# Two-layer graph network on a dense adjacency: rows and columns dealt anew, whole groups loaded in four transfers and turned at once

## The edit

Rows and columns are dealt to the blocks in another order, so that the 16 strips (32 rows each) of a group lie 64 rows apart in `adj`, where before four of them lay 512 rows apart in each of four steps. So a group can be loaded in pieces of 1, 2 or 4 steps: the very first group in pieces of one step, row blocks 0, 1 and 9 to 15 of the first pass in pieces of two, row blocks 2 to 8 and all of the second pass in one piece. A piece is four transfers (one for each partition quarter) and one turn. The groups of one column block now load the whole 256 columns of their pair (2 MB in place of 1 MB) and turn the half that they use. The loads of x for the first group stand ahead of (one column block) and behind the group, those of later groups behind it as before. The sums are put in the order of rows by the copy out of PSUM. At the end, the copy of a column of x for the last row block stands ahead of GpSimd's work on the row block before, and VectorE's last layer norm has a buffer of its own, that of `part`.

```diff
 class Group:
+        size = 1 if n == 0 else 4 if second or 2 <= r <= UPPER_TO else 2
+        self.pieces = [(a, a + size) for a in range(0, 4, size)]
...
-        for t in range(UT):
-            at = max(at, g.first - (FAR_AHEAD if far else TURN_AHEAD) + t * len(g.cols))
-            chunk_at.setdefault(at, []).append((g, t))
+        for a, b in g.pieces:
+            at = max(at, g.first - (FAR_AHEAD if far else TURN_AHEAD) + a * len(g.cols))
+            turn_at.setdefault(at, []).append((g, a, b))
...
-    a_chunks = adj.rearrange("(S w b t i) (C q k) -> S b t C q i w k",
-                             w=4, b=4, t=UT, i=Q, q=4, k=B)
+    a_tiles = adj.rearrange("(S s b i) (C q k) -> S b C q i s k",
+                            s=STRIPS, b=PAIR, i=Q, q=4, k=PAIR * P)
...
         def load_half(queue, g, half):
...
-            for t in range(UT):
+            tile = a_tiles[g.r // 2, g.r % 2, g.cols[0] // 2]
+            strips = room(g).rearrange("p (s k) -> p s k", s=STRIPS)
+            for a, b in g.pieces:
                 for q in (2 * half, 2 * half + 1):
-                    dst = buffer[q * Q:(q + 1) * Q, t * 4 * wide_k:(t + 1) * 4 * wide_k]
-                    src = a_chunks[g.r // 4, g.r % 4, t, g.cols[0] // 4, q]
-                    queue.dma_start(dst.rearrange("p (w k) -> p w k", w=4),
-                                    src[:, :, at:at + wide_k]).then_inc(chunk_loaded[k][t], 16)
+                    queue.dma_start(strips[q * Q:(q + 1) * Q, 4 * a:4 * b], tile[q, :, 4 * a:4 * b]
+                                    ).then_inc(piece_loaded[k][a], 16)
+        def load_group(queue, g, half):
+            cols = g.cols if g.job == 0 else ()
+            if g.n == 0:
+                load_x(queue, cols[0], half)
+            load_half(queue, g, half)
+            for c in cols[g.n == 0:]:
+                load_x(queue, c, half)
...
-            def turn(g, t):
-                size = Q * g.units * 4
-                dve.wait_ge(chunk_loaded[place[g.n]][t], landed[g.n])
-                chunk = room(g)[:, t * size:(t + 1) * size]
-                nc.vector.transpose(chunk, chunk).then_inc(turned, 1)
+            def turn(g, a, b):
+                dve.wait_ge(piece_loaded[place[g.n]][a], landed[g.n, a])
+                size = STRIPS // 4 * PAIR * P
+                piece = room(g)[:, a * size:b * size]
+                if len(g.cols) == 1:
+                    piece = piece.rearrange("p (x b k) -> p b x k", b=PAIR, k=Q)[:, g.cols[0] % 2]
+                nc.vector.transpose(piece, piece).then_inc(turned, 1)
...
-                nc.scalar.activation(agg[:, j % 2, :], acc(j), ACT.Copy).then_inc(agg_ready, 1)
+                nc.scalar.activation(agg_strips(j), by_strips(acc(j)), ACT.Copy
+                                     ).then_inc(agg_ready, 1)
...
+            v_last = part[:, len(with_part) % 2].rearrange("p (t d) -> p t d", t=UT)
             dve.wait_ge(last_whole, 1)
             dve.wait_ge(act_done, NJ)
-            step(nc.vector.scalar_tensor_tensor(v[:, :, :], act_out[:, :, :], OUT_EPS,
+            step(nc.vector.scalar_tensor_tensor(v_last, act_out[:, :, :], OUT_EPS,
...
             def row_block1(j):
                 r = jobs[j][1]
+                if j == NJ - 2:
+                    c = jobs[-1][1]
+                    pool.wait_ge(mul_done, max(unit.u for unit in units if unit.c == c) + 1)
+                    g.tensor_copy(x_full[:, c, :, D - 1], x1_last[:, c]).then_inc(last_whole, 1)
                 pool.wait_ge(act_done, j + 1)
...
                 row_block1(j)
-            r = jobs[-1][1]
-            pool.wait_ge(mul_done, max(unit.u for unit in units if unit.c == r) + 1)
-            g.tensor_copy(x_full[:, r, :, D - 1], x1_last[:, r]).then_inc(last_whole, 1)
```

More of the change, by code:

```diff
@@ L204, in build @@
     in_order = [3, 4, 5, 0, 1, 2, 6]
-    place, before, landed, held = [], [], [], {}
+    place, before, held = [], [], {}
+    landed, in_buffer, turns_to = {}, {}, []
     for g in groups:
@@ L216, in build @@
         place.append(k)
-        landed.append(64 * len(held[k]))
+        for a, b in g.pieces:
+            in_buffer[k, a] = in_buffer.get((k, a), 0) + 64
+            landed[g.n, a] = in_buffer[k, a]
+        turns_to.append((turns_to[-1] if turns_to else 0) + len(g.pieces))
     def taken_over(g):
@@ L239, in build @@
         loads_at.setdefault(at, []).append(g)
-    chunk_at = {}
+    turn_at = {}
     at = -FAR_AHEAD
@@ L243, in build @@
         far = g.second or g.r <= UPPER_TO
-        for t in range(UT):
-            at = max(at, g.first - (FAR_AHEAD if far else TURN_AHEAD) + t * len(g.cols))
-            chunk_at.setdefault(at, []).append((g, t))
-    a_chunks = adj.rearrange("(S w b t i) (C q k) -> S b t C q i w k",
-                             w=4, b=4, t=UT, i=Q, q=4, k=B)
-    x_rows = x.rearrange("(S q b t i) d -> S b q i t d", q=4, b=4, t=UT, i=Q)
-    out_rows = out.rearrange("(S q b t i) d -> S b q i t d", q=4, b=4, t=UT, i=Q)
-    w_rows = w.rearrange("(S q b t i) -> S q (b t) i", q=4, b=4, t=UT, i=Q)
+        for a, b in g.pieces:
[3 more added lines that the diff above has]
+                            s=STRIPS, b=PAIR, i=Q, q=4, k=PAIR * P)
+    x_rows = x.rearrange("(S q t b i) d -> S b q i t d", q=4, b=PAIR, t=UT, i=Q)
+    out_rows = out.rearrange("(S q t b i) d -> S b q i t d", q=4, b=PAIR, t=UT, i=Q)
+    w_rows = w.rearrange("(S q t b i) -> S q (t b) i", q=4, b=PAIR, t=UT, i=Q)
     with ExitStack() as ctx:
@@ L283, in build @@
         w_turn = sb("w_turn", [P, NB * UT])
[L284 to L287, removed]
+        w_in = sb("w_in", [P, NB // 2, UT, PAIR])
+        exp_w = sb("exp_w", [P, NB // 2, UT, PAIR])
+        gate = sb("gate", [P, NB // 2, UT, PAIR])
+        keep = sb("keep", [P, NB // 2, UT, PAIR])
         minus_half = sb("minus_half", [P, UT])
@@ L305, in build @@
         fin = ps("fin", [P, 2, 2, B])
-        chunk_loaded = [[sem(f"chunk_loaded{k}_{t}") for t in range(UT)] for k in range(NALL)]
+        piece_loaded = [[sem(f"piece_loaded{k}_{a}") for a in range(4)] for k in range(NALL)]
         turned = sem("turned")
@@ L349, in room, with squares @@
             return there[:, half:half + NB // 2].rearrange("p c t d -> p (c t d)")
+        def squares(a):
+            return a.rearrange("p (s t b k) -> p b t s k", s=STRIPS, t=UT, b=PAIR)
         def unit_of(a, unit):
-            g = unit.group
-            rows = a[:, 0:STRIPS * g.units * Q].rearrange("p (s k) -> p s k", s=STRIPS)
-            return rows[:, :, unit.at * Q:(unit.at + 1) * Q]
+            return squares(a)[:, unit.c % 2, unit.t]
         def pair_of(a, unit):
[L358 to L361, removed]
+            return squares(a)[:, unit.c % 2, unit.t:unit.t + 2]
         def high_room(pair):
@@ L378, in acc_z, with by_strips, agg_strips @@
             return sums[:, 2 + j % 2, :]
+        def by_strips(a):
+            return a.rearrange("p (q t i) -> p q t i", q=4, t=UT)
+        def agg_strips(j):
+            return agg[:, j % 2, :].rearrange("p (t q i) -> p q t i", q=4, t=UT)
         def out_dense(j, t):
@@ L423, in load_half, with load_x @@
                     queue.wait_ge(z_ready, min(taken_over(g)[1], NB - 1))
-            buffer = room(g)
-            wide_k = len(g.cols) * P
-            at = (g.cols[0] % 4) * P
-            for t in range(UT):
+            tile = a_tiles[g.r // 2, g.r % 2, g.cols[0] // 2]
+            strips = room(g).rearrange("p (s k) -> p s k", s=STRIPS)
+            for a, b in g.pieces:
                 for q in (2 * half, 2 * half + 1):
-                    dst = buffer[q * Q:(q + 1) * Q, t * 4 * wide_k:(t + 1) * 4 * wide_k]
-                    src = a_chunks[g.r // 4, g.r % 4, t, g.cols[0] // 4, q]
-                    queue.dma_start(dst.rearrange("p (w k) -> p w k", w=4),
-                                    src[:, :, at:at + wide_k]).then_inc(chunk_loaded[k][t], 16)
[L434 to L438, removed]
+                    queue.dma_start(strips[q * Q:(q + 1) * Q, 4 * a:4 * b], tile[q, :, 4 * a:4 * b]
+                                    ).then_inc(piece_loaded[k][a], 16)
+        def load_x(queue, c, half):
+            for q in (2 * half, 2 * half + 1):
+                queue.dma_start(x_full[q * Q:(q + 1) * Q, c], x_rows[c // 2, c % 2, q]
+                                ).then_inc(x_loaded[c], 16)
+        def load_group(queue, g, half):
[5 more added lines that the diff above has]
+                load_x(queue, c, half)
         last_out = agg.rearrange("p k (t d) -> p k t d", t=UT)[:, NJ % 2]
@@ L445, in store_last @@
             for q in (2 * half, 2 * half + 1):
-                queue.dma_start(out_rows[r // 4, r % 4, q], last_out[q * Q:(q + 1) * Q]
+                queue.dma_start(out_rows[r // 2, r % 2, q], last_out[q * Q:(q + 1) * Q]
                                 ).then_inc(last_stored, 16)
@@ L453, in _ @@
             for g in groups:
-                load_half(sp, g, 0)
-                if g.job == 0:
```

(56 more changed lines are left out.)

## What the kernel has to compute

```python
# first layer
agg = relu((adj @ x) @ W_agg)
s   = sigmoid(w)[:, None]
x1  = layernorm(x + s * agg + (1 - s) * x)
# second layer
support  = x1 @ weight
adj_norm = adj / adj.sum(axis=1, keepdims=True)
out      = layernorm(x1 + relu(adj_norm @ support) + 1e-4)
```

## Where the time went without the edit

| | |
|---|---|
| time, median of 3 runs | 1646.3 us (1646.01 to 1648.03) |
| the profiled execution, its own time | 1646.42 us |
| its span in the profile | 1644.6 us |
| TensorE busy | 1603.7 us (98%) |
| VectorE busy | 1376.1 us (84%) |
| ScalarE, GpSimd busy | 413.6 us (25%), 639.8 us (39%) |
| moved by DMA | 429.42 MB, mean 261 GB/s |
| chain that ended last | PE 90%, ACTq 3%, DVE 3%, DMA 3%, POOL 1% |

### One profiled run, no edit

How to read it: one execution, slowest core, us unless ns; L and a number is a source line. 1 busy time by engine, 2 the same in 40 slices (tenths; PEclk the granted TensorE clock), 3 DMA queues, 4 the chain that set the end, 5 groups by cost and what they waited for, 6 DMA issues and landing times.

```text
span 1644.6 us, 18143 instructions
## 1 busy us (share of the span) xinstructions
PE 1603.7 (98%) x5550; PEld 1027.2 (62%) x5550; DVE 1376.1 (84%) x1221; ACT 413.6 (25%) x521; POOL 639.8 (39%) x950
## 2 busy tenths in 40 slices
PE   6999999999999999999999999999899999999996
PEld 2444565666666777777777877887454555555553
DVE  5668898888888968887998988889697898889885
ACT  0000222332233322333333334343111112212221
POOL 2004744044051422505050505048217545755575
PEclk9999999999999999999999999999999999999998
DMA  9999999999899578978786777678999999999990
GB/s 302 328 329 346 311 292 287 263 274 265 227 251 259 146 216 217 245 205 238 192 238 188 214 200 208 186 198 236 316 345 339 295 320 350 308 348 339 309 291 20
DMA packets 475792, 429.42 MB, mean 261 GB/s; under 512 B 54256, under 2 KB 472944, under 8 KB 475696
## 3 DMA queue, kind: packets, MB, share of 16 engines
q1 hardware_dynamic: 235296, 208.38, 45.5%
q10 hardware_dynamic: 235728, 208.57, 44.7%
q0 software_dynamic: 4672, 11.31, 2.0%
HBM read 420.18 MB, written 7.86 MB: 260 GB/s over the span
## 4 chain that ended last, share of the span: by engine, by line
PE 90%; ACTq 3%; DVE 3%; DMA 3%; POOL 1%; issue 0%; ACT 0%; POOLq 0%
PE sums L463 88%; ACTq L431 3%; PE fin L519 2%; DMA a_full<-adj 1%; DVE a_lo L604 1%; DMA in_z_lo<-adj 1%; DVE a_full L599 1%; DVE in_x_hi L599 1%; DMA x_full<-x 0%; DVE in_z_hi L599 0%; ACT a_hi L536 0%; POOL sq L390 0%; DVE x_hi L604 0%; POOL y_out L799 0%; POOL v L409 0%
## 5 line engine op out<-in xcount | busy, mean ns | idle before, releaser
L599 DVE STREAM_TRANSPOSE a_full<-a_full 128x1024 f32<-128x1024 f32 (+1 forms) x520 | 616.6, 1210 | 45.4 <-DMA a_full<-adj 44.8
L463 PE MATMUL sums<-a_full,x_full 128*128 128x512 f32 x948 | 425.3, 596 | 16.2 <-DMA x_full<-x 13.6
L604 DVE TENSOR_TENSOR a_lo<-a_full,a_hi 128x1024 fp32r<-128x1024 f32 x184 | 240.6, 1311 | 89.0 <-ACT a_hi L536 88.9
L463 PEld LDWEIGHTS sums<-a_full,x_full 128*128 128x128 f32 x948 | 179.6, 191 | 214.9 <-issue 185.3
L536 ACT ACTIVATE a_hi<-a_full 128x1024 fp32r<-128x1024 f32 x184 | 188.2, 1054 | 428.8 <-DVE a_full L599 192.8
L758 POOL DMA_DIRECT2D partial<-part x14 | 9.2, 658 | 516.8 <-ACT part L550 516.8
L463 PE MATMUL sums<-a_lo,x_hi 128*128 128x512 f32 x500 | 200.3, 401 | 0.9 <-DVE a_lo L604 0.8
L463 PE MATMUL sums<-a_lo,z_hi 128*128 128x512 f32 x470 | 188.0, 400 | 1.5 <-DVE a_lo L604 1.5
L463 PE MATMUL sums<-a_hi,z_lo 128*128 128x512 f32 x434 | 189.3, 436 | 0.0
L463 PE MATMUL sums<-a_hi,z_hi 128*128 128x512 f32 x434 | 170.3, 393 | 0.0
L463 PE MATMUL sums<-a_hi,x_lo 128*128 128x512 f32 x360 | 156.2, 434 | 4.2 <-ACT a_hi L536 4.2
(11 more groups left out here) (113 smaller groups left out, 2051.1 us busy)
## 6 DMA issues: line engine op xcount, KB each, us to landing
a_full<-adj SPq DMA_DIRECT2D x1016, 128.0 KB, 5.8
a_full<-adj ACTq DMA_DIRECT2D x1016, 128.0 KB, 6.6
in_z_hi<-adj SPq DMA_DIRECT2D x192, 128.0 KB, 7.1
in_z_hi<-adj ACTq DMA_DIRECT2D x192, 128.0 KB, 7.9
in_z_lo<-adj SPq DMA_DIRECT2D x192, 128.0 KB, 7.2
in_z_lo<-adj ACTq DMA_DIRECT2D x192, 128.0 KB, 8.2
in_x_hi<-adj SPq DMA_DIRECT2D x144, 128.0 KB, 8.4
in_x_hi<-adj ACTq DMA_DIRECT2D x144, 128.0 KB, 9.0
```

The costliest lines, as they stand in the source:

```text
L463: return nc.tensor.matmul(dst, left, right, start=start, stop=False, skip_group_check=True)
L599: nc.vector.transpose(chunk, chunk).then_inc(turned, 1)
L604: nc.vector.tensor_tensor(pair_of(room(unit.group, low=True), unit), pair_of(room(unit.group), unit), high_of(pair).bitcast(F32), ALU.subtract
```

## Measured

The edit hardly moved the run time (+0.38%).

| | before | after |
|---|---|---|
| time, median (us) | 1647.07 (6 runs, 1646.01 to 1648.03) | 1653.7 (6 runs, 1652.25 to 1657.86) |
| span of the profiled execution (us) | 1644.6 | 1650.4 |
| TensorE busy (us) | 1603.7 | 1605.2 |
| VectorE busy (us), instructions | 1376.1, 1221 | 1347.4, 695 |
| moved (MB) | 429.42 | 436.45 |

The kernel became slower: the ratio is 1.0038, with a 95% interval of 1.0025 to 1.0051, or +6.6 us. VectorE works 28.7 us less, and the time still rises.

The account below looks back on a forecast made before the run. TensorE was taken to set the time almost everywhere (busy 1603.7 of 1644.6 us), leaving about 41 us idle to win from. The sum was 1646.3 - 2.7 - 2.5 + 0.5, about 1641.5 us, range 1633 to 1653 us.

Parts of the forecast that it names:

- The step that failed: VectorE's turn of a whole group delays low parts queued behind it, but these run several units ahead: +0 to 1 us.
- The fewer transfers: A quarter of the issues in row blocks 2 to 8 and the second pass: TensorE's stalls shrink 2 to 3 us.
- The 7 MB more: Strongest way to slower: single-column groups add 21 us of transfer; if prefetch doesn't hide it, TensorE starves, about 1656 us.
- The tail: At the end, with GpSimd's copy moved ahead and a separate buffer, VectorE's last layer norm starts sooner: -2.7 us.

## Looking back

### Why the prediction was wrong

The prediction was 1641.5 us, with a range of 1633 to 1653 us, and faster as the likelier side; it measured 1653.7 us, 6.6 us slower than before.

A product in several parts needs a high part from ScalarE and a low part from VectorE, which also turns every group. The main cause is the turn of a whole group in one instruction, by its length of 4.4 us or by its place in VectorE's order; the two were altered together. With nothing altered in the changed kernel but its turns, each cut back to one step and put where it had been, the time is 1647.56 us, 6.1 us less and level with the kernel before (1647.26 us). VectorE works in one order, and a low part that TensorE needs soon stands behind a turn that is needed much later. In row block 2 TensorE waits 2.04 us for a low part behind a turn of 4.43 us; in the kernel before, turns of 1.23 us alternate with the low parts there. One turn of 128 x 4096 takes 4.44 us (mean), four of 128 x 1024 took 4 x 1.22 = 4.9 us. Between the changed kernel and the one with its turns cut back VectorE saves 23.7 us of work (1347.4 against 1371.1 us), which buys no time, and one turn holds up what stands behind it for 4.4 in place of 1.2 us. A turn also holds it up while it waits for its own load: TensorE's longest wait in the changed kernel behind the start, 7.1 us that end at 1154.5 us, lies behind 3.1 us in which VectorE waits for a load and a turn of 4.45 us.

- The step that failed: "one turn of a whole group holds VectorE for four turns' length", but the low parts behind it "run several units ahead", so 0 to 1 us. With the turns alone cut back and put where they were, it measured 6.1 us. The mechanism was named, and priced by the lead that low parts have in the program's order. The lead that they have in the traces is shorter: in row block 2 VectorE comes late out of a stage in which it waits for every load, ScalarE's high parts are ready at 180.8 us, and the second low part ends almost 9 us later.
- The fewer transfers: 2 to 3 us were expected from fewer issues on ScalarE. The direction was right and the size too small: with short turns (one step each), going from 16 transfers for each group to the longer ones lowers the time from 1652.25 to 1647.56 us, 4.7 us. By the traces the longer ones lose 2.8 us by row block 1 (the prediction put 0 there) and gain 3.3 us in row block 15 and 3.9 us behind 1466 us, in the second pass, where the prediction had seen nothing to win from fewer transfers by themselves. Two issues take ScalarE 0.92 us, eight 3.75 us. The Trainium skill (DMA: Bandwidth & Descriptors, "Rules for kernel authors") says that spreading transfers over several issuing engines gives no bandwidth and only saves issue time; here the trace shows that issue time as the price, on an engine that also computes (no run moved the issue to another engine).
- The 7 MB more: they stood in the prediction as the way to slower, with 1656 us, and at zero in the sum. Put into the kernel before alone, with its 16 transfers for each group, they cost 4.4 us (1651.62 against 1647.26 us); with the longer transfers of the change their cost was not measured. That 1656 us lies near the measured 1653.7 us is luck. TensorE was to starve for loads, but in the trace with the 7 MB alone ScalarE's issue of the last loads takes 11.68 in place of 9.36 us, and TensorE waits for a high and a low part, about 1 us in all. How the rest of the 4.4 us is lost stays open.
- The tail: -2.7 us were expected, called the surest term. The new tail alone on the kernel before gives 1647.03 against 1647.26 us: nothing. VectorE did start at once, but the span ended 10.4 us behind GpSimd's last stores, before and after. The prediction took the last wait of the engine that stores last for the one that ends the kernel, and did not look at GpSimd's own end. That GpSimd's stores set the end fits the traces of all eight kernels, but no run moved them alone.

The four ways to load and turn, all with the new order of rows and columns (the dealing), the 7 MB and the new tail (short is one step at a time, long is as in the change, two or four steps at a time):

| | short turns | long turns |
|---|---|---|
| short transfers | 1652.25 us | 1688.69 us |
| long transfers | 1647.56 us | 1653.7 us |

Long turns cost 6.1 us with long transfers and 36.4 us with short ones. As the traces are read, the delay on ScalarE and the one on VectorE lie one behind the other on the way to the same low part; no run takes them apart. The sum from the kernel before: the dealing, the bytes and the tail with short pieces +5.0 us (1652.25 - 1647.26; the bytes alone +4.4 us), long transfers -4.7 us, long turns +6.1 us. What stays open is how much of the 6.1 us is the length of a turn and how much its place in VectorE's order. With low parts merely put ahead of turns at the same unit the kernel took 1652.65 us, too near to 1653.7 us to tell.

### What to carry to other kernels

On an engine that works in one order, the length of a prefetch instruction is a latency for everything urgent behind it: join instructions only up to the slack that the trace shows for what follows them, and count what the joining saves as zero where the engine isn't the limit. Joining transfers is another matter from joining the work on them: it paid here, 4.7 us with short turns, where the engine that issues also computes; take the two apart before timing them together. An instruction that waits for a load holds up what stands behind it by that wait as well. Before a tail is shortened, look for every engine's distance to the end, not only that of the one that stores last.

### What was not expected of the hardware

A wait of several microseconds costs TensorE more than itself. The changed kernel ahead of, in and behind its longest wait (the windows' columns as in the stages above):

```profile
1140.00:1147.00 7.00, 7.00 (x31) 5.64 (x31) 5.81 (x4) 2.52 (x3) 6.42 (x5) 1.00 1.10 327
1147.00:1154.00 7.00, 0.44 (x2) 0.01 (x1) 5.07 (x2) 0.67 (x1) 0.88 (x1) 0.74 1.11 301
1154.00:1158.00 4.00, 3.46 (x8) 2.79 (x9) 3.87 (x3) 0.00 (x0) 0.00 (x0) 0.50 1.13 255
1158.00:1162.00 4.00, 4.00 (x13) 3.10 (x13) 4.00 (x3) 1.06 (x1) 0.00 (x0) 0.67 1.13 199
```

It is idle for 7.1 us, then the granted clock is 0.50 (1.2 of 2.4 GHz), and 14 products start 0.43 us apart, where they had started 0.23 us apart; by 1160.7 us it is at full speed again. That is 14 x 0.2 = 2.8 us more. The Trainium skill (TensorE: Matmul & The Clock Gate, "What's actually happening") says that idling throttles the engine and activity releases it; the trace agrees, with 0.50 behind the wait. The kernel before has such a stretch too, near 1162 us (0.57), so this sets the two kernels apart by little.

With the new dealing the span ends 11.7 us behind GpSimd's last stores (1650.4 - 1638.7; 11.7 to 11.8 us in all five kernels that have it), with the old one 10.4 us (in all three). That is 1.3 us which no term of the prediction holds. Why was not tried.
